# Routed experts in two ways: dense over all sixteen experts, and by tiles of 128 rows of one expert group

**Trace summary.** How to read it: one execution, slowest core, us unless ns; L and a number is a source line. 1 busy time by engine, 2 the same in 40 slices (tenths; PEclk the granted TensorE clock), 3 DMA queues, 4 the chain that set the end, 5 groups by cost and what they waited for, 6 DMA issues and landing times.

```text
span 1613.2 us, 35120 instructions
## 1 busy us (share of the span) xinstructions
PE 1539.4 (95%) x11936; PEld 1313.5 (81%) x11936; DVE 1239.3 (77%) x4564; ACT 892.6 (55%) x2948; POOL 212.5 (13%) x286
## 2 busy tenths in 40 slices
PE   2999999999999999869999999999999999999998
PEld 2788888888888888747888888888888888888887
DVE  3799999999999999846777667667766766776664
ACT  2888888888888888823333332333333233333332
POOL 3222222222222222000000000000000000000000
PEclk9899999999999999969999999999999999999999
DMA  1000000000000000000000000000000000000000
GB/s 52 20 24 23 24 23 23 23 23 23 24 23 24 23 24 23 6 8 1 14 14 1 14 14 14 1 14 14 1 14 14 14 1 14 14 14 1 14 14 13
DMA packets 19472, 25.78 MB, mean 16 GB/s; under 512 B 3360, under 2 KB 17088, under 8 KB 19168
## 3 DMA queue, kind: packets, MB, share of 16 engines
q1 hardware_dynamic: 14176, 14.63, 3.0%
q0 software_dynamic: 5120, 8.92, 2.2%
HBM read 15.15 MB, written 8.39 MB: 15 GB/s over the span
## 4 chain that ended last, share of the span: by engine, by line
PE 53%; DVE 3%; ACT 0%; issue 0%; POOL 0%; DVEq 0%; POOLq 0%
PE out_ps L907 16%; PE gate_ps L894 16%; PE up_ps L894 16%; PE combine_ps L888 2%; PE misc_ps L865 1%; PE misc_ps L857 1%; PE misc_ps L880 0%; DVE hid L1096 0%; PE misc_ps L872 0%; DVE hid_lo L1103 0%; ACT hid_hi L1203 0%; DVE beats L1057 0%; DVE rank L1058 0%; DVE ties L1056 0%; DVE stats L961 0%
## 5 line engine op out<-in xcount | busy, mean ns | idle before, releaser
L639 ACT ACTIVATE probs<-probs,neg_max 128x128 f32<-128x128 f32 x1024 | 396.4, 391 | 23.3 <-DVE recip L464 15.2
L1203 ACT ACTIVATE hid_hi<-hid 128x512 fp32r<-128x512 f32 x192 | 121.3, 632 | 316.1 <-DVE hid L1096 316.1
L1198 ACT ACTIVATE silu<-gate_ps 128x512 f32<-128x512 f32 x192 | 115.0, 599 | 251.0 <-PE gate_ps L894 250.8
L894 PE MATMUL up_ps<-xT,ffn_hi 128*128 128x512 f32 x768 | 242.1, 396 | 0.0
L894 PE MATMUL gate_ps<-xT,ffn_hi 128*128 128x512 f32 x768 | 241.8, 396 | 0.0
L456 DVE CUSTOM_DVE_ANT_0 probs<-scores_ps,mask 128x128 f32<-128x128 f32 x1024 | 228.1, 281 | 10.2 <-issue 10.2
L907 PE MATMUL out_ps<-ffn_hi,hid_hi 128*128 128x256 f32 x768 | 220.8, 288 | 1.0 <-DVE hid_lo L1103 1.0
L907 PE MATMUL out_ps<-ffn_lo,hid_hi 128*128 128x256 f32 x768 | 215.0, 280 | 0.0
L907 PE MATMUL out_ps<-ffn_hi,hid_lo 128*128 128x256 f32 x768 | 214.6, 279 | 0.0
L639 ACT ACTIVATION_READ_ACCUMULATOR probs<-probs,neg_max 128x1 f32 x1024 | 194.3, 190 | 0.0
L1103 DVE TENSOR_TENSOR hid_lo<-hid,hid_hi 128x512 fp32r<-128x512 f32 x192 | 132.8, 691 | 60.9 <-ACT hid_hi L1203 50.1
(11 more groups left out here) (126 smaller groups left out, 2647.6 us busy)
## 6 DMA issues: line engine op xcount, KB each, us to landing
out<-h SPq DMA_DIRECT2D x16, 512.0 KB, 2.9
piece<-in_ffn_w SPq DMA_DIRECT2D x32, 144.0 KB, 2.2
probs<-in_attn_w SPq DMA_DIRECT2D x1, 1024.0 KB, 5.5
emb_rows<-in_emb,idx_pair POOLq DMA_INDIRECT x64
a_rows<-in_lora_a,idx_pair POOLq DMA_INDIRECT x64
router_raw<-in_router SPq DMA_DIRECT2D x1, 128.0 KB, 2.1
expert_sel_raw<-in_sel SPq DMA_DIRECT2D x1, 128.0 KB, 2.2
ident<-in_ident SPq DMA_DIRECT2D x1, 64.0 KB, 2.0
```

The lines of the kernel that those rows point to most:

```text
L639: last = nc.scalar.activation(probs[:, j, :], probs[:, j, :], ACT.Exp, bias=neg_max[:, j:j + 1], scale=-1.0, accum_out=sums[:, j:j + 1])
L894: mm = nc.tensor.matmul(ps[:], w[a][:, k, c * P:(c + 1) * P], xT[:, parity, b, k, :], start=(k == 0 and n == 0), stop=(k == KC - 1 and n = ...
L1198: nc.scalar.activation(silu[:, p % 2, :], gate_ps[p % 2][:], ACT.Silu).then_inc(silu_done, 1)
L1203: nc.scalar.activation(hid_hi[:, p % 2, :], hid[:, p % 2, :], ACT.Copy).then_inc(hid_hi_done, 1)
```

**Starting point.**

| | before |
|---|---|
| measured time, median of 3 | 1614.72 us (1613.74 to 1617.84) |
| the profiled execution's own time | 1614.9 us |
| its span in the profile | 1613.2 us |
| PE busy | 1539.4 us, 95% |
| PE weight loads busy | 1313.5 us, 81% |
| DVE busy | 1239.3 us, 77% |
| ACT busy | 892.6 us, 55% |
| POOL busy | 212.5 us, 13% |
| share of the chain that ended last | PE 53%, DVE 3%, everything else under 1% |
| first instruction of the layernorm of the expert block | 697.4 us |

**Reference program.**

```python
def _route(xf, router_w, correction_bias):          # E=16 experts, G=4 groups of EPG=4, K=4
    logits = xf @ router_w.T
    scores = jax.nn.sigmoid(logits)
    sb = scores + correction_bias
    grp_top = jax.lax.top_k(sb.reshape(S, G, EPG), PER_GROUP_K)[0]     # PER_GROUP_K = 2
    group_scores = grp_top.sum(axis=-1)
    _, group_idx = jax.lax.top_k(group_scores, TOPK_GROUP)             # TOPK_GROUP = 2
    # only the experts of the two chosen groups stay candidates
    masked = jnp.where(score_mask > 0, sb, -jnp.inf)
    _, topk_idx = jax.lax.top_k(masked, K)
    w = jnp.take_along_axis(scores, topk_idx, axis=1)
    w = w / (w.sum(axis=-1, keepdims=True) + 1e-20)
...
xf = layernorm(h)                                   # S=8192 rows, C=256
sg = xf @ shared_gate_w.T                           # shared hidden width 512
su = xf @ shared_up_w.T
shared_out = jax.nn.silu(sg) * su @ shared_down_w.T
g = jnp.einsum('sc,ech->esh', xf, gate_w)           # expert hidden width 64
u = jnp.einsum('sc,ech->esh', xf, up_w)
h2 = jax.nn.silu(g) * u * combine.T[:, :, None]
routed = jnp.einsum('esh,ehc->sc', h2, down_w)
return h + shared_out + routed
```

**Change tried.** The dense pass over a group of 512 tokens keeps only the 4 shared chunks. The layernorm moves from DVE to ACT, the choice of the four experts is done with `max` and `match_replace` in place of pairwise comparisons, and its steps stand between the 4 chunks. For every token the number of a slot in a DRAM table is computed for each of its two expert groups (prefix counts by small matmuls in `number`). The normed row of 256 values, the four weights and the number of the result row (264 floats) are scattered there by indirect DMAs of GpSimd, 8 for each group of tokens, from three row buffers. Then 134 tiles (99 for the first 12 groups of tokens, 35 for the rest; 128 would be full) are loaded, each 128 rows of one expert group. A tile is transposed, multiplied with gate and up of four experts (256 hidden columns), gated and weighted row by row, transposed back, multiplied with the down weights, copied out of PSUM and scattered to DRAM by one indirect DMA. Which weights a tile uses is read from a small table into a register. At the end the two result rows of every token are read back, 1 MB for 512 tokens in pieces of 4 KB, and added to `h`: from tile 106 on for the first 12 groups, after the last tile for the other four.

```diff
--- before.py
+++ after.py
...
+A_GROUPS = 12
+TILES = (2 * TOK * A_GROUPS // P + 3, 2 * TOK * (GROUPS - A_GROUPS) // P + 3)
+TILE0 = (0, TILES[0])
+TILE_MAX = max(TILES)
+ALL_TILES = sum(TILES)
...
+XS = 8
+BACK_TILE = 106
+BUFS = 3
+ADD_TILE = 106
+STORE_TILE = 114
...
+        def load(t):
+            k = t % XS
+            row = sp.value_load(table[0:1, 0, t:t + 1], min_val=0, max_val=SLOTS - P)
+            need(sp, result_in[t % 2], 16 * (t // 2 - 3))
+            sp.dma_start(xs[:, k, :], rows_d[bass.ds(row, P), :]).then_inc(tile_in[k], 16)
+        def fetch(g):
+            need(sp, back_added, 2 * (g - BUFS) + 2)
+            sp.dma_start(back_rows(g), results[:, g]).then_inc(back_in[g % BUFS], 16)
+        def store(g):
+            sp.wait_ge(back_added, 2 * g + 2)
+            sp.dma_start(out_rows[:, GT * g:GT * g + GT, :], h[:, GT * g:GT * g + GT, :]).then_inc(stored, 16)
...
+            g = (t - BACK_TILE) // 2
+            if (t - BACK_TILE) % 2 == 0 and 0 <= g < A_GROUPS:
+                if g == 0:
+                    for k in range(2):
+                        sp.wait_ge(result_in[k], 16 * ((TILES[0] + 1 - k) // 2))
+                fetch(g)
...
+        def scatter(g, k):
+            b = g % BUFS
+            if k == 0:
+                pool.wait_ge(slots_ready, g + 1)
+            else:
+                pool.wait_ge(first_in, GT * 16 * (g + 1))
+            nc.gpsimd.tensor_copy(rows[:, b, :, D:ROW], labels[:, b, k]).then_inc(labelled, 1)
+            pool.wait_ge(labelled, 2 * g + k + 1)
+            for t in range(GT):
+                at = bass.IndirectOffsetOnAxis(ap=slot_int[:, b, k, t:t + 1], axis=0)
+                nc.gpsimd.indirect_dma_start(out=rows_d, out_offset=at, in_=rows[:, b, t, :],
+                                             in_offset=None).then_inc(scattered[b] if k else first_in, 16)
...
+        def scatter_result(t):
+            pool.wait_ge(result_out, t + 1)
+            at = bass.IndirectOffsetOnAxis(ap=xs[:, t % XS, ROW_AT:ROW_AT + 1].bitcast(I32), axis=0)
+            nc.gpsimd.indirect_dma_start(out=results_d, out_offset=at, in_=silu[:, t % 2, D:2 * D],
+                                         in_offset=None).then_inc(result_in[t % 2], 16)
...
+        def number(g):
+            pe.wait_ge(marked, g + 1)
+            a = part(g)
+            nc.tensor.matmul(slot_ps, before[:], group_on[:], start=True, stop=False, skip_group_check=True)
+            for t in range(GT - 1):
+                nc.tensor.matmul(slot_ps[:, t + 1:, :], ones[:],
+                                 group_on[:, t, :].unsqueeze(1).to_broadcast([P, GT - 1 - t, EG]),
+                                 start=False, stop=False, skip_group_check=True)
+            mm = nc.tensor.matmul(slot_ps, ones[:], count[:, a, :].unsqueeze(1).to_broadcast([P, GT, EG]),
+                                  start=False, stop=True, skip_group_check=True)
+            mm.then_inc(slots_done, 1)
...
+        def block_of(g):
+            parity = g % 2
+            following = g < GROUPS - 1
+            for p in range(SHARED):
+                need(pe, silu_done, SHARED * g + p - 1)
+                up_or_gate(g, parity, CH_ROUTED + p, gate_w, gate_ps[p % 2], first=(p == 0)).then_inc(gate_done, 1)
+                if p == 0:
+                    logits(g, parity)
+                if p == 3:
+                    number(g)
+                need(pe, hid_done, SHARED * g + p - 1)
+                up_or_gate(g, parity, CH_ROUTED + p, up_w, up_ps[p % 2]).then_inc(up_done, 1)
+                if p >= 2 and following:
+                    turn_x(g + 1, 1 - parity, p - 2)
                 if p > 0:
                     down(g, p - 1)
-                elif not first:
-                    down(g - 1, CH - 1)
-        pe.wait_ge(zeros_set, 4)
-        turn_x(0, 0)
-        turn_x(0, 1)
-        pe.wait_ge(consts_cast, 2)
+                elif g > 0:
+                    down(g - 1, SHARED - 1)
+                if p == 0:
+                    turn_scores(g)
+                if p == 1 and g == A_GROUPS:
+                    pe.wait_ge(score_out, g + 1)
+                    sum_up(0)
+        def turn_tile(t):
+            pe.wait_ge(tile_in[t % XS], 16 * (t // XS + 1))
+            need(pe, tile_lo, t - 1)
+            for k in range(KC):
+                mm = nc.tensor.transpose(tile_ps[t % 2][:, k * P:(k + 1) * P], xs[:, t % XS, k * P:(k + 1) * P],
+                                         ident[:])
+            mm.then_inc(tile_turned, 1)
+
+        def gate_and_up(t, column):
+            pe.wait_ge(tile_lo, t + 1)
+            need(pe, product_done, t - 1)
+            at = (t % 2) * P
+            for k in range(KC):
+                for n, (a, b) in enumerate(PASSES):
+                    mm = nc.tensor.matmul(gate_ps[t % 2][:].rearrange("p (w n) -> p w n", w=2),
+                                          xT[:, 0, a, k, at:at + P], both_w[b][:, :, k, bass.ds(column, D)],
+                                          start=(k == 0 and n == 0), stop=(k == KC - 1 and n == 2))
+            mm.then_inc(both_done, 1)
+
+        def turn_mid(t):
+            pe.wait_ge(weighted, t + 1)
+            need(pe, mid_lo, t - 1)
+            for c in range(2):
+                mm = nc.tensor.transpose(up_ps[t % 2][:, c * P:(c + 1) * P],
+                                         hid[:, t % 2, D + c * P:D + (c + 1) * P], ident[:])
+            mm.then_inc(mid_turned, 1)
+
+        def result(t, column):
+            pe.wait_ge(mid_lo, t + 1)
+            need(pe, result_out, t - 1)
+            mid = (hid_hi, hid_lo)
+            whole = (ffn_hi, ffn_lo)
+            for c in range(2):
+                for n, (a, b) in enumerate(PASSES):
+                    mm = nc.tensor.matmul(out_ps[t % 2][:, 0:D], mid[a][:, t % 2, c * P:(c + 1) * P],
+                                          whole[b][:, bass.ds(2 * column + (DOWN_AT + c * D), D)],
+                                          start=(c == 0 and n == 0), stop=(c == 1 and n == 2))
+            mm.then_inc(result_done, 1)
...
+        pe.wait_ge(shared_added, 2 * GROUPS)
+        columns = {}
+        for t in range(ALL_TILES):
+            if t == TILES[0]:
+                pe.wait_ge(tabled, 2)
+            columns[t] = pe.value_load(table[0:1, 1, t:t + 1], min_val=0, max_val=3 * D)
+            gate_and_up(t, columns[t])
+            if t == 0:
+                sum_up(1)
+                pe.wait_ge(table_step, TABLE_STEPS + 1)
+                turn_tile(1)
+            if t >= 2:
+                result(t - 2, columns.pop(t - 2))
+            if t + 2 < ALL_TILES:
+                turn_tile(t + 2)
+            if t >= 1:
+                turn_mid(t - 1)
+        turn_mid(ALL_TILES - 1)
+        for t in (ALL_TILES - 2, ALL_TILES - 1):
+            result(t, columns.pop(t))
     @block.vector
     def _(dve):
...
+            for t in range(GT):
+                last = nc.vector.max(top[:, t, :], candidates[:, t, 0:E])
+            mark(last)
+            settle()
+            mark(nc.vector.memset(top[:, :, 4:8], CEILING))
+            settle()
+            for t in range(GT):
+                last = nc.vector.match_replace(left[:, t, :], top[:, t, :], candidates[:, t, :], -CEILING)
+            mark(last)
+            settle()
...
+        def block_of(g):
+            parity = g % 2
+            following = g < GROUPS - 1
+            hidden(g, 0)
+            low_hidden(g, 0)
+            if g > 0:
+                finish(g - 1)
+            hidden(g, 1)
+            low_hidden(g, 1)
+            if g == A_GROUPS:
+                read_ends(0)
+            rank_groups(g, g + 2 if g + 2 < GROUPS else None)
+            if g == A_GROUPS:
+                tile_table(0)
+            hidden(g, 2)
+            if following:
+                low_x(g + 1, 1 - parity, 0)
+            low_hidden(g, 2)
+            choose(g)
+            hidden(g, 3)
+            if following:
+                low_x(g + 1, 1 - parity, 1)
+            low_hidden(g, 3)
+            weigh_and_place(g)
...
+        def low_tile(t):
+            at = (t % 2) * P
+            dve.wait_ge(tile_hi, t + 1)
+            ps = tile_ps[t % 2][:, 0:D].rearrange("p (k n) -> p k n", k=KC)
+            tt(xT[:, 0, 1, :, at:at + P], ps, xT[:, 0, 0, :, at:at + P].bitcast(F32), ALU.subtract
+               ).then_inc(tile_lo, 1)
+        def mid(t):
+            q = t % 2
+            dve.wait_ge(tile_silu, t + 1)
+            tt(hid[:, q, 0:D], gate_ps[q][:, D:2 * D], silu[:, q, 0:D], ALU.mult).then_inc(product_done, 1)
+            dve.wait_ge(product_done, t + 1)
+            need(dve, mid_turned, t - 1)
+            tt(hid[:, q, D:2 * D].rearrange("p (e n) -> p e n", e=4), hid[:, q, 0:D].rearrange("p (e n) -> p e n", e=4),
+               xs[:, t % XS, D:D + 4].unsqueeze(2).to_broadcast([P, 4, D // 4]), ALU.mult).then_inc(weighted, 1)
+        def low_mid(t):
+            dve.wait_ge(mid_hi, t + 1)
```

(200 more changed lines are left out.)

558 lines of the change are left out of this document (317 added, 241 removed).

**Outcome.** Change in run time: -6.9%.

The kernel after the change takes 1504.39 us (median of 4, 1504.31 to 1504.87). Its ratio to the kernel before is 0.9314, with a 95% interval of 0.9298 to 0.933: faster by 110 us. The profiled execution has a span of 1502.5 us. The expert block falls from 916 to 807 us (its first layernorm instruction starts at 697.4 us before and at 695.4 after).

A forecast was written before the change was run, and what follows sets the result against it. TensorE was taken to set the pace, with allowances for other engines: 697 before the block + 14 + 10 start + 360 dense pass + 5 switch + 382 tiles + 15 add-back + 25 end = 1508, rounded to 1505 us, range 1450 to 1570.

The forecast's parts named there:

- The main cause: Expert block: TensorE sets the pace, busy for all of a 56 us window; the change drops 8 of 12 chunks.
- The shared pass: Dense pass over four remaining chunks: 20.5 us of TensorE a group, taken as 22.5 us, 360 us for 16 groups.
- the allowance for the interlock: Dense pass: TensorE and VectorE (estimated 18 us) interlock through two buffers, so 22.5 us a group against TensorE's 20.5.
- The start: Beginning of the expert block: stays near 14 us at a granted clock of 0.50, with 10 us more for a slower first group.
- 17.1, 1.4 and 1.7 us: TensorE's work per dense group: four chunks, logits, then transposes, prefix counts and score turns; summed to some 20.5 us.
- The hand-over: Switch from the dense pass to the tiles: costs 5 us.
- The steady tile: Routed tiles: 2.55 us of TensorE work each, taken as 2.85 us, 382 us for 134 tiles.
- chain of back-transpose, high part and low part: Within a tile: this chain to the result runs about as long as the matmuls hiding it, so 2.85 us a tile.
- The add-backs: Adding back the first 12 groups beside the tiles: falls on VectorE in bursts, 15 us more.
- The strongest way to the other side: Tiles: two result buffers, scatter round trip over 7.6 us, 3.8 us a tile, about 1635 us; no chance of its own.
- The tail: After the last tile: the last results, their reading, adding and storing take 25 us.
- The sum: Whole kernel: all terms added give 1508 us, rounded down to 1505.

**Why the prediction was right in its number, and where its steps missed.**

The forecast was 1505 us (range 1450 to 1570), and 1504.4 was measured. The number came out so closely because errors of both signs cancelled.

**The main cause, right.** The kernel is 110 us faster because TensorE's matmuls set the pace of the whole expert block, and the change drops 8 of 12 chunks from the dense pass. TensorE was busy 882.83 of 888 us before. The dropped chunks took 35.6 us of every group (8 chunks of 4.22 us and 8 spread matmuls of 0.23), some 570 us for 16 groups. What replaces them is about 408 us of tiles, 22 us of hand-over and 26 us of tail, 456 us. Slot counting and other small work make what is left of a group 0.9 us longer, 14 us in all; the start is 4 us shorter, and the old kernel had an end of 5 us too. That gives 109 us, the difference of the two spans in the expert block (916 and 807 us). With every gate chunk of the shared pass multiplied twice, the kernel took 1591.9 us, 89 us more by the ratios, where the pace of the added matmuls (64 chunks of 1.40 us) gives 90. So a matmul there still costs its full pace.

**Why not twice as much.** Half the routed rows is half the matmul pace, 270 of 540 us, and that part was saved. A tile takes 2.10 us for its own twelve matmuls and 2.81 in all: transposes (0.44 us), the weights picked by a register (0.25 us) and a little more come on top, 95 us over 134 tiles. Six tiles of padding cost 13 us, the first and last tiles, slower than the steady ones, 12 us; and hand-over, the slow stretch beside the reading back (81.6 us for 22 tiles that would take 62) and the tail cost 22, 20 and 26 us.

**The shared pass, over-estimated.** I took 22.5 us a group for an interlock between TensorE and VectorE, 2 us over TensorE's own 20.5. From the first gate matmul (705.3 us) to the end of the last down matmul (1046.5) a group takes 21.3 us, with TensorE busy 331 of 336 us. The step that failed is the allowance for the interlock, 19 us too much for 16 groups: VectorE, busy 249 of 336 us, or 15.8 us a group where I had estimated 18, kept up. The start failed as well: 14 us and 10 more for a slower first group were forecast, and the first gate matmul came 10 us after the first layernorm instruction, with the first group already in the 21.3 us. That is 14 us too much. Two small errors stand in the pace: the twelve down matmuls of a chunk were read as 1.48 us from a chunk that follows four small transposes (starts at 1056.56, 1056.76 and then every 0.12 us), where most take 1.40; and 17.1, 1.4 and 1.7 us make 20.2, not 20.5.

**The hand-over, under-estimated.** 5 us were forecast; TensorE stood empty for 20, and the first gate of the tiles came 22 us after the last down matmul. It was no work of the hand-over but, for the greater part, an order: the last pad scatter of the first region stood in GpSimd's queue behind the row scatters of the last group, and the loads of the tiles waited for it. With the four pads issued two groups earlier the kernel took 1485.1 us (ratio 0.919), 20 us less.

**The steady tile, right in size, wrong in cause.** I forecast 2.55 us of TensorE work and 2.85 in all, the rest for the chain of back-transpose, high part and low part. Steady tiles take 2.81 us on average. But with the weights of every tile at a constant address, and that chain unchanged, a tile took 2.56 us and the kernel 1478.9 us. The step that failed is the chain as the cause of the rest: the 0.25 us belong to the register that picks the weights. They are not paid by its load alone: with the load kept and its value unused the tile stayed at 2.56 us (1481.0 us in all). Whether its use alone pays them is open.

**The add-backs, right in size, wrong in cause.** I forecast 15 us more, for the bursts of additions on VectorE. The stretch lost about 20 us. Cutting the additions from 2.48 to 0.36 us per group of tokens won nothing (1507.0 us). The step that failed is the additions as the limit. What held the tiles was the landing of the result scatters, two in flight: 6 to 7 us each beside the reads of 1 MB and the stores of 512 KB (the two were not parted), against a median of 2.6 us over the kernel. With four in flight the kernel took 1497.0 us, 8 us less, and tile loads of 7.5 us and the additions became the next limit.

The Trainium skill, "DMA: Bandwidth & Descriptors", section "Anatomy of one DMA — SWDGE (gpsimd) path", puts a GpSimd-issued DMA at about 2.0 us plus its bytes over 436 GB/s, an estimate of 2.3 us for the 128 KB of a result tile. By that figure, the trace agrees where the DMA engines are a third busy (2.6 us), and not where they are 80 to 90% busy.

**The strongest way to the other side** was this same round trip of two result buffers, at 3.8 us a tile for all 134 tiles and 1635 us. It came true only in the 22 tiles beside the additions, at 3.71 us; in the steady stretch four buffers changed nothing (2.81 us). **The tail** was forecast at 25 us and took 26, from the last copied result at 1476.3 us to the end: one landing (2.4 us), then 5.8 and 8.9 us of reading and the additions, with nothing left to hide them.

**The sum, against what was measured.** To the first gate matmul of the tiles the forecast was 1086 us and it came at 1068.1; tiles and additions had 397 us and took 408; the tail had 25 and took 26. So 18 us too many ahead of the tiles were met by 12 too few behind, and the sum of 1508 is 6 us over the span of 1502.5. Rounding it down took 3 us, and the measured time stands 2 us over the span: the closeness of 1505 is luck.

**What to carry to other kernels.**

When a dense product is replaced by gathered tiles, price a tile by all that TensorE does for it, transposes and register addresses included, and then look for the seams: the hand-over and the tail cost 48 us here, where the old kernel had an end of 5 us. In a queue shared by several jobs, find the last entry that the next stage waits for; issuing the pad scatters two groups earlier won 20 us. Size the number of buffers in flight by the landing time under the load of that stage, not by the median of the kernel.

**What the runs showed that I had not expected.**

- Loading a register from SBUF and using it in the addresses of twelve matmuls cost TensorE 0.25 us a tile, as a gap ahead of the first of them (2.81 and 2.56 us); loading it without using it cost nothing that shows (2.56 us).
- A result scatter of 128 rows landed in a median of 2.6 us over the kernel and in about 6 to 7 us beside reads of 1 MB and stores of 512 KB, with the DMA engines 84% busy.
- The granted clock was 0.56 on average over the 20 us in which TensorE stood empty, so for most of them the lower level of 1.2 GHz, and the first gate group of the tiles took 2.92 us in place of 1.66. With a hand-over of 3 us the granted clock stayed at 1.00, the level of 2.4 GHz.
